# Attention maxima two batches ahead and projections three pairs ahead, in a fused block kernel

## The edit

The maxima now run two batches ahead of the scores (one before), and normalization, transposes and projections of q and k three pairs ahead (two before). V is projected one pair ahead; ScalarE copies it in one piece into a plain buffer, and GpSimd places it in the spread buffer `v_aug`. SyncE sends the negated maxima, which ScalarE sent. The stacks are read one half at a time, in each iteration, ahead of the writing of the next parts. VectorE's program of the iterations is written out with constants, without a loop, and an extra semaphore increment (`wait_apart`) is left out wherever the value waited for is a constant. The order of bank A's uses changes with it. Cut to its core:

```diff
+        v_plain = norm_space[:, 512:1024]
...
         def use_xnT(n):
-            return 0 if first(n) else 6 * n - 3
+            return 4 * n if isinstance(n, int) and n < 3 else 6 * n - 4
...
-                nxt=not known(b) or b + 1 < BATCH,
+                nxt2=not known(b) or b + 2 < BATCH,
+                nxt3=not known(b) or b + 3 < BATCH,
...
-                v=u == 0 and (not known(n) or n < PAIRS),
-                stack=u == 0 and (not known(n) or n + 1 < PAIRS),
-                a=u == 1 and (not known(n) or n + 2 < PAIRS),
+                v=u == 1 and (not known(n) or n + 1 < PAIRS),
+                vcopy=u == 0 and (not known(n) or 1 <= n < PAIRS),
+                a=u == 1 and (not known(n) or n + 3 < PAIRS),
+                write=u == 0 and (not known(n) or n + 2 < PAIRS),
...
             eng.wait_ge(semaphore, value)
-            eng.sem_inc(waits_met, 1)
+            if not known(value):
+                eng.sem_inc(waits_met, 1)
...
+            def send_negmax(n, u, r):
+
+                sp.wait_ge(a_free, use_nm(n, u) + 1)
+                for part in range(2):
+                    sp.dma_start(q_stack[r][KMAX + part:KMAX + part + 1, u, :, :],
+                                 negmaxT[part * HEADS:(part + 1) * HEADS, :]).then_inc(nm_in[u], 16)
...
                 write_parts(0, 0)
-                read_stacks(0, 0)
+                read_stack(1, 0, 0)
+                read_stack(1, 0, 1)
                 write_parts(1, 1)
+                read_stack(1, 1, 0)
+                send_negmax(0, 0, 0)
+                send_negmax(0, 1, 0)
...
-                    if has["stack"]:
-
-                        wait(sp, st_full, 24 * n)
-                        read_stacks(i + r, 1 - r)
-                    if has["a"]:
+                    if has["nxt3"]:
+
+                        if not first(b):
+                            wait_apart(sp, st_full, 12 * b)
+                        if u == 0:
+                            read_stack(i + 1 + r, 1 - r, 1)
+                        else:
+                            read_stack(i + 2, r, 0)
+                    if has["write"]:
                         for half in range(2):
                             wait_apart(sp, stack_in[r][half], 96 * (i + 1))
                         write_parts(n + 2, r)
+                    if has["nxt2"]:
+                        send_negmax(n + 1, u, 1 - r)
...
+            def place_v(n):
+
+                wait_apart(pool, a_free, use_v(n) + 1)
+                if not first(n):
+                    wait_apart(pool, pv_done, 8 * n)
+                src = v_plain[:, :].rearrange("p (t h d) -> p t h d", t=4, d=HD)
+                for g4 in range(HEADS // BANDS):
+                    heads, k = slice(BANDS * g4, BANDS * (g4 + 1)), g4 % 3
+                    ins = g.tensor_copy(v_aug[:, :, heads, 9 * k:9 * k + HD], src[:, :, heads, :])
+                ins.then_inc(v_ready, 1)
...
-                wait(act, pv_done, 8 * n)
-                src = BA[:, :].rearrange("p (t h d) -> p t h d", t=4, d=HD)
-                for g in range(HEADS // BANDS):
-                    heads, k = slice(BANDS * g, BANDS * (g + 1)), g % 3
-                    ins = s_.copy(v_aug[:, :, heads, 9 * k:9 * k + HD], src[:, :, heads, :])
-                ins.then_inc(a_free, 1)
+                wait(act, v_ready, n)
+                s_.copy(v_plain, BA[:, :]).then_inc(a_free, 1)
...
                     if has["main"]:
                         exps(b, 3, (1,))
-                        if has["nxt"]:
-                            evac_negmax(n if u == 0 else n + 1, 1 - u)
-                            send_negmax(n if u == 0 else n + 1, 1 - u, r if u == 0 else 1 - r)
+                        if has["nxt2"]:
+                            evac_negmax(n + 1, u)
                         exps(b, 3, (2,))
...
-                maxima(0, range(12))
-                split_negmax(0)
+                norm_pair(2)
+                for b in range(2):
+                    maxima(b, range(12))
+                    split_negmax(b)
...
-                attention_loop(dve, iteration)
+                for b in range(BATCH + 2):
+                    iteration(b // 4, b % 4)
...
                 negmax_transposes(0, 0)
+                xn_transposes(2)
+                project(wq_s, use_q(2), 0)
+                project(wk_s, use_k(2), 0)
                 pe.wait_ge(stack_in[0][1], 96)
+                for unit in range(12):
+                    unit_max(1, unit // 3, unit % 3, 0, 1)
+                negmax_transposes(0, 1)
+                pe.wait_ge(stack_in[1][0], 96)
                 for unit in range(2):
-                    unit_max(1, 0, unit, 0, 1)
+                    unit_max(2, 0, unit, 1, 0)
...
-                                project(wq_s, use_q(n + 2), r)
+                                xn_transposes(n + 3)
                             if has["prev"]:
                                 pv_transposes(b)
                         if g == 1:
                             if has["main"]:
+                                if u == 0:
+                                    pe.wait_ge(v_ready, n + 1)
                                 weigh_values(b, 0, u)
                             if has["a"]:
-                                project(wk_s, use_k(n + 2), r)
+                                project(wq_s, use_q(n + 3), 1 - r)
                         if g == 2:
+                            if has["a"]:
+                                project(wk_s, use_k(n + 3), 1 - r)
```

More of the change, by code:

```diff
@@ L222, in macaron @@
         k_split = sem("k_split")
+        v_ready = sem("v_ready")
         part_out = [sem(f"part_out{r}") for r in range(2)]
@@ L282, in use_xnT @@
         def use_xnT(n):
-            return 0 if first(n) else 6 * n - 3
+            return 4 * n if isinstance(n, int) and n < 3 else 6 * n - 4
         def use_q(n):
-            return 1 if first(n) else 6 * n - 2
+            return use_xnT(n) + 1
         def use_k(n):
-            return 2 if first(n) else 6 * n - 1
+            return use_xnT(n) + 2
         def last(n):
@@ L294, in use_v @@
         def use_v(n):
+            if first(n):
+                return 3
             return 6 * n + 4 if last(n) else 6 * n + 7
         def use_nm(n, u):
-            if last(n):
-                return 6 * n + (5 if u else 3)
-            return 6 * n + (8 if u else 6)
+            if first(n):
+                return (7, 11)[u]
+            if isinstance(n, int) and n >= PAIRS - 2:
+                return 6 * n + 6 + 2 * u - 3 * (n - PAIRS + 2)
+            return 6 * n + 6 + 5 * u
         def known(v):
@@ L330, in attention_loop @@
                 iteration(0, v)
-            with eng.Fori(1, BATCH // 4 - 1) as i:
+            with eng.Fori(1, BATCH // 4 - 2) as i:
                 for v in range(4):
                     iteration(i, v)
-            for v in range(4):
-                iteration(BATCH // 4 - 1, v)
+            for i in range(BATCH // 4 - 2, BATCH // 4):
+                for v in range(4):
+                    iteration(i, v)
             for v in range(2):
@@ L414, in write_parts, with read_stack @@
                                  part[:, :, :].rearrange("p a (u t) -> p (a u) t", u=2)).then_inc(part_out[r], 16)
-            def read_stacks(half, r):
-                sp.wait_ge(part_out[r], 32 * (half + 1))
+            def read_stack(written, r, u):
+                sp.wait_ge(part_out[r], 32 * written)
                 line = HEADS * SEQ
                 half_part, part = HD * line, 2 * HD * line
[L421 to L430, removed]
+                for a in range(PARTS):
+                    rows_of_a = slice(a * PARTS * HD, (a + 1) * PARTS * HD)
+                    q_src = bass.AP(tensor=part_dram.tensor, offset=((r * 2 + 0) * PARTS + a) * part + u * half_part,
+                                    ap=[[line, HD], [0, PARTS], [1, line]])
+                    k_src = bass.AP(tensor=part_dram.tensor, offset=(r * 2 + 1) * PARTS * part + u * half_part,
+                                    ap=[[line, HD], [part, PARTS], [1, line]])
+                    for stack, src in ((q_stack[r], q_src), (k_stack[r], k_src)):
+                        sp.dma_start(stack[rows_of_a, u, :, :].rearrange("p h t -> p (h t)"),
+                                     src).then_inc(stack_in[r][u], 16)
+            def send_negmax(n, u, r):
[3 more added lines that the diff above has]
+                                 negmaxT[part * HEADS:(part + 1) * HEADS, :]).then_inc(nm_in[u], 16)
             def attention():
@@ L589, in attention @@
                 pair(1, 32, 0)
+                place_v(0)
+                pair(2, 32, 1)
                 def iteration(i, v):
                     b, n, u, r, has = stages(i, v)
+                    if has["vcopy"]:
+                        place_v(n)
                     if has["a"]:
-                        pair(n + 2, 32 * (i + 1), 1 - r) if r == 0 else pair(n + 2, 32 * (i + 2), 1 - r)
```

(66 more changed lines are left out.)

## What the kernel has to compute

```python
x = x + 0.5 * ffn(layernorm(x))          # 4 groups of 2 experts, the best group per token
# attention on h = layernorm(x): B=32, T=256, C=128, HEADS=16, D=8
q = (h @ Wq.T + bq).reshape(B, T, H, D)
k = (h @ Wk.T + bk).reshape(B, T, H, D)
v = (h @ Wv.T + bv).reshape(B, T, H, D)
scores = einsum('bqhd,bkhd->bhqk', q, k) * attn_scale
scores = where(mask, -inf, scores)       # causal inside blocks of 64 tokens, earlier blocks seen
out = einsum('bhqk,bkhd->bqhd', softmax(scores), v).reshape(B, T, C)
x = x + out @ Wo.T + bo
x = x + 0.5 * ffn(layernorm(x))
```

## The kernel as it stood

| | before |
|---|---|
| time, median of 3 runs | 1204.65 us (1200.9 to 1209.34) |
| the profiled execution | 1200.72 us, span 1199.0 us |
| TensorE busy | 978.9 us (82%) |
| VectorE busy | 860.8 us (72%) |
| ScalarE busy | 513.9 us (43%) |
| GpSimd busy | 472.6 us (39%) |
| maxima on VectorE, L1042, reductions and accumulator reads | 332.2 us and 145.4 us |
| exponentials on ScalarE, L734 | 223.7 us |

### One profiled run, no edit

One profiled execution on the slowest core, in us unless ns is written; L12 is line 12 of the kernel. 1 busy time (PEld: TensorE's weight loads), 2 busy tenths in 40 slices (PEclk: granted clock), 3 DMA queues, 4 the chain that ended last, 5 costly groups with the idle time before them and its releaser, 6 DMA issues.

```text
span 1199.0 us, 29598 instructions
## 1 busy us (share of the span) xinstructions
PE 978.9 (82%) x8220; PEld 725.9 (61%) x8221; DVE 860.8 (72%) x4056; ACT 513.9 (43%) x1137; POOL 472.6 (39%) x490
## 2 busy tenths in 40 slices
PE   2823999999944898999999899989996259999996
PEld 2811777778822565666666566656664147778785
DVE  7987666667645787788888888888884955555553
ACT  1213333333311555566566565655654223333332
POOL 8135566666522211222222221222200356666662
PEclk9999999999965999999999999999998569999998
DMA  8015111111164223332223333333300611111110
GB/s 256 0 44 103 42 43 40 43 41 41 36 159 148 76 85 107 109 100 89 90 92 96 90 99 94 106 107 103 91 22 1 144 27 43 40 41 42 41 43 14
DMA packets 77372, 89.58 MB, mean 75 GB/s; under 512 B 9149, under 2 KB 68165, under 8 KB 72289
## 3 DMA queue, kind: packets, MB, share of 16 engines
q1 hardware_dynamic: 66528, 70.93, 20.7%
q0 software_dynamic: 8704, 17.13, 5.3%
q10 hardware_dynamic: 2048, 0.53, 0.2%
HBM read 58.88 MB, written 30.22 MB: 74 GB/s over the span
## 4 chain that ended last, share of the span: by engine, by line
PE 52%; DVE 24%; issue 8%; DMA 7%; ACT 4%; ACTq 3%; DVEq 1%; SPq 1%; POOL 0%; POOLq 0%
PE bank L1264 10%; DVE bank L1042 8%; PE bank L1218 5%; PE bank L1219 5%; PE bank L1220 5%; PE bank L1229 5%; DMA q_stack<-negmaxT 4%; DVE maxs L1042 4%; ACTq L699 3%; PE bank L1288 3%; PE bank L1313 2%; PE bank L1332 2%; PE bank L1356 2%; DVE prob L922 2%; PE bank L1170 2%
## 5 line engine op out<-in xcount | busy, mean ns | idle before, releaser
L1042 DVE CUSTOM_DVE_ANT_0 bank<-bank,mask_qk 128x256 f32<-128x256 f32 (+1 forms) x1024 | 332.2, 390 | 94.9 <-PE bank L1313 57.6
L734 ACT ACTIVATE prob<-bank 128x512 f32<-128x512 f32 x384 | 223.7, 601 | 137.5 <-PE bank L1332 76.5
L1008 DVE SCALAR_TENSOR_TENSOR ffn_space<-ffn_space,prob,bank 128x256 f32<-128x256 f32 x272 | 118.7, 478 | 149.5 <-ACT ffn_space L657 145.3
L653 ACT COPY ffn_space<-bank 128x256 f32<-128x256 f32 x272 | 88.0, 376 | 258.4 <-PE bank L1229 258.4
L539 POOL DMA_INDIRECT prob<-token_rows,ids x136 | 138.8, 1021 | 45.6 <-issue 40.1
L1264 PE MATMUL bank<-down_s,ffn_space 128*128 x1088 | 152.0, 283 | 1.3 <-ACT ffn_space L653 1.3
L1042 DVE DVE_READ_ACCUMULATOR2_ANT maxs<- 128x1 f32 x1024 | 145.4, 142 | 0.0
L1264 PEld LDWEIGHTS bank<-down_s,ffn_space 128*128 128x128 f32 x1088 | 131.9, 191 | 15.6 <-issue 7.8
L575 POOL TENSOR_TENSOR rows<-rows,bo_s 128x512 f32 (+1 forms) x16 | 20.5, 1278 | 268.0 <-DVE norm_space L1029 268.0
L1313 PE MATMUL bank<-k_stack,q_stack 96*128 96x256 bf16 x512 | 96.8, 282 | 11.6 <-DMA k_stack<-qk_parts 8.6
L1332 PE MATMUL bank<-q_stack,k_stack 98*128 98x256 bf16 x512 | 99.5, 276 | 0.0
(11 more groups left out here) (188 smaller groups left out, 2033.8 us busy)
## 6 DMA issues: line engine op xcount, KB each, us to landing
q_stack<-qk_parts SPq DMA_DIRECT2D x96, 192.0 KB
k_stack<-qk_parts SPq DMA_DIRECT2D x96, 192.0 KB
qk_parts<-ffn_space SPq DMA_DIRECT2D x32, 384.0 KB, 2.8
token_rows<-rows SPq DMA_DIRECT2D x16, 528.0 KB, 9.2
rows<-x SPq DMA_DIRECT2D x8, 520.0 KB, 7.2
rows<-in_x SPq DMA_DIRECT2D x8, 512.0 KB, 7.1
prob<-token_rows,ids POOLq DMA_INDIRECT x136, 2.6
x<-norm_space,ids POOLq DMA_INDIRECT x68, 2.3
```

Of the source, the lines that this page charges most:

```text
L653: s_.copy(hidT[:, 1 - w, cols], HT[1 - w][:, cols]).then_inc(f_hTs, 1)
L734: s_.activation(dst, src[:, :], ACT.Exp).then_inc(st_free, 1)
L1008: ins = v_.scalar_tensor_tensor(hid[:, w, h], silu[:, w, h], slot_rows[:, u, W0 + e:W0 + e + 1], UP[w][:, h], ALU.mult, ALU.mult)
L1042: ins = v_.tensor_tensor_reduce(src[:, j * keys:(j + 1) * keys], src[:, j * keys:(j + 1) * keys], mask_qk[:, 0:keys], 1.0, LEAST, ALU.add, ...
```

## Expected

The prediction took the chain of waits through the maxima, which leaves TensorE idle in each batch, as the bound. Batches -36, start +13 and end -3 us sum to -26 us, giving 1179 us, range 1162 to 1195 us.

## Timing with the edit

Faster: a run takes 3.4% less time than it did.

The changed kernel takes 1165.35 us, the median of 4 runs (1163.54 to 1165.59), against 1204.36 us for the kernel before in the same series (1200.9 to 1209.34). The ratio is 0.9658, with a 95% interval of 0.9622 to 0.9694: 39 us less. The profiled execution spans 1163.7 us.

A forecast was written before the change was run, and what follows sets the result against it.

The forecast's parts named there:

- TensorE's idle time as the price of the gain: Middle of attention: TensorE idles some 1.4 us per 16.6 us batch; about 1.2 us expected back, 36 us over 30 batches.
- The lead takes the transfer off the chain: Attention batches: negated maxima ready a batch earlier, so TensorE no longer waits for the row transfer (3.96 us).
- ScalarE's issuing holds back the exponentials: Attention batches: ScalarE's two issues of row transfers delay its next exponential, 1.71 us for one; SyncE issuing them ends this.
- VectorE loses its register waits and increments: VectorE in attention: register waits and extra semaphore increments go away; no size of its own given.
- The start costs 13 us: Before first scores: twelve more maxima 11.5 us, third pair's projections about 7 us, some 5 us hidden; about 13 us added.
- The 3 us forecast for the end: End of attention: about 3 us back, since one more batch goes without maxima.
- GpSimd's spreading of V fits into its idle time: Attention: ScalarE copies V once instead of four times; GpSimd's spreading should fit its idle time; no size given.
- The other side: Steady state: VectorE and TensorE, handing three banks to and fro, stay the limit; only 0.2 us a batch back, about 1209 us.

## Afterwards

### Why the prediction was right about the time and wrong about the cause

**The main cause.** The 39 us come from three parts of the change that act together: the stacks are read in halves, SyncE issues the transfers of the negated maxima, and VectorE's program has no loop. With these three alone, the kernel before took 1155.3 us against 1199.3 us in the same series. With the last two alone it took 1226.2 us, and taking the split of the reads from a changed kernel with one batch of lead raised it from 1158.2 to 1247.2 us. The split reads keep the DMA engines free when the small row transfer must get through, and only then do the other two parts shorten the chain: putting back VectorE's loop alone in the changed kernel cost 17.2 us, ScalarE's issuing alone 14.8 us, both 39 us. So the split isn't enough by itself in the changed kernel: with both put back, its reads are still in halves, and it took 1204.4 us. In the kernel before, the split by itself was not run.

**The time** was forecast at 1179 us, in a range of 1162 to 1195 us; 1165.35 us lies within it, near its lower end.

**TensorE's idle time as the price of the gain.** The forecast took 1.2 us back in each batch, 36 us in all. Measured were about 1.3 us a batch, some 40 us over 30 batches. The size was well taken: over four batches TensorE's idle time was 6.0 of 66.2 us in the kernel before and 1.9 of 60.9 us in the kernel with one batch of lead, which keeps the changed kernel's pace and whose profile lacks no mask products; that is 1.0 us a batch less. But the idle time says what can be gained, not what will gain it, and that the forecast was near although its main step failed is partly luck: other parts of the same change freed that time.

**The lead takes the transfer off the chain.** This is the step that failed. The forecast said that negated maxima ready a batch earlier end TensorE's wait. The wait did end, but with the maxima only one batch ahead and the rest of the change in place a pair of batches took 30.42 us against 30.45, TensorE waited 1.1 us in all for the transfer, and the kernel took 1158.2 us. The transfer was late because twelve reads ran ahead of it, not because it was issued late. The forecast didn't speak of SyncE's reads at all. Whether two batches of lead would make the transfer harmless even behind the reads was not run; the kernel doesn't need it.

**ScalarE's issuing holds back the exponentials.** Right in the changed kernel: it is worth 0.9 us a pair, 14.8 us. In the kernel before, moved alone, it brought nothing (1209.8 us): the transfers then stood in the same queue as the reads, and TensorE's waits for them rose from 15.2 to 28.6 us.

**VectorE loses its register waits and increments.** Wrong in its reason. With the loop back, pairs without a turn of the loop took 30.47 us, as without it; the turn costs 5.2 to 5.5 us of standstill, four times. In the kernel before, the idle time at a turn was only 2.0 us and was put down to TensorE, against 1.4 us at the same place without a turn, so the loop's price could not be read there. Why the turn is that much shorter there stays open.

**The start costs 13 us.** Right: the first scores moved from 390.6 to 403.7 us. The 3 us forecast for the end were right too: from the first scores to the next routing the changed kernel takes 487.7 us, and with one batch of lead it takes 490.3, which is 2.6 us more. Against the kernel before this stretch fell by 48.5 us, of which some 40 are the steady batches and 2.6 the end; where the remaining 6 lie was not looked into.

**GpSimd's spreading of V fits into its idle time.** Right: its copies take 0.3 us each, and TensorE shows no wait for them. The projections three pairs ahead and V's way aren't needed for the gain either: the kernel of 1155.3 us has neither.

**The other side,** VectorE and TensorE handing banks to and fro at the old pace, did not come: a pair of batches fell from 33.1 to 30.45 us, and VectorE's busy share rose to 90 of 100 us.

### What to carry to other kernels

When an engine waits for a small transfer, look first at what the DMA queues were given just before it: large reads that are cut up and moved away from that moment can be worth more than starting the chain a stage earlier, which also costs a longer start. Undo each part of a bundle alone, and also do it alone in the kernel before: here two parts worth 15 and 17 us when removed brought nothing, or harm, when added. A loop's turn that shows as 2 us of idle time in one kernel can cost over 4 us in another, so its price is better measured by taking the loop out.

### What the runs showed of the hardware

A turn of VectorE's loop of four batches went with 5.2 to 5.5 us of standstill in the changed kernel, and with 7.4 to 7.8 us when ScalarE issued the row transfers; in the kernel before the idle time there was 2.0 us. Two transfers of 8 KB issued behind twelve stack reads and two writes of the same queue landed 8 us after the first issue, with 3.2 us for the issuing itself. TensorE's granted clock, 1.00 at 2.4 GHz, was 0.88 to 0.93 in the mean of windows where it stood idle for 2.1 to 6.7 us in every second batch, and was 1.00 where those waits were gone. In the kernel before it fell to 0.66 in the mean of the 5 us after waits of 1.8 us (at 439, 476 and 807 us), and stayed at 1.00 after waits of 1.2 and 1.3 us (at 543 and 576 us), but also after one of 2.5 us (at 676 us).
